# First attention of a four-layer kernel: row minimum and exponentials read straight from PSUM, causal mask added by TensorE

## The chip, the cores and the metric

One Trainium2 chip; the program runs on 8 of its cores at once, each with its own copy of the inputs and its own share of the second half's rows. The metric is the device time in microseconds of the slowest core. The profile is that of the slowest core of one profiled execution.

## What is computed

Four post-norm layers over x of shape (2, 1024, 128): causal attention with 16 heads of 64, an int8-quantised linear layer, a second causal attention with a ghost term in the softmax sum, and a gated feed-forward net with ternary weights. The change is in the first attention alone:

```python
q, k, v = (proj(wq), proj(wk), proj(wv))
scores = jnp.einsum('bhqd,bhkd->bhqk', q, k) * scale
causal = jnp.tril(jnp.ones((S, S), dtype=bool))
scores = jnp.where(causal, scores, -jnp.inf)
probs = jax.nn.softmax(scores, axis=-1)
out = jnp.einsum('bhqk,bhkd->bhqd', probs, v)
x = _layernorm(x + einsum(out, wo))
```

Each core computes this attention for one batch in full (8 tiles of 128 queries, 16 heads).

## The kernel before, in words

All engines walk one list of steps, PLAN, in the same order; each engine does its part of a step and waits on semaphores for the others. The list of the first attention comes from `first_heads` (L125 to L160). It has 32 rounds, four for each of 8 pairs of heads. In a round n both heads (e = 0, 1) of the pair are done for one BIG query tile (tile 7 - n % 4: 1024, 896, 768, 640 keys) and one LITTLE tile (tile n % 4: 128, 256, 384, 512 keys); together always 1152 columns. After three rounds (LAG) the value products of the round follow.

Numbers are kept as high and low parts so that TensorE's fast products add up to fp32 accuracy: a product of two values takes three matmuls (`three`, L647; `scores`, L786), and the probabilities go to the value product as fp16 high and low.

The work of a round on each engine, in the order of the plan:

- TensorE: BIG scores of both heads into `big0`, `big1` (two PSUM banks each; `scores`, L786, matmuls at L806); the items of the round; value products of head 0 of round n - 3 (`values`, L817; L813 to L815); LITTLE scores into `small0`, `small1` (banks 4 and 5); value products of head 1.
- Items prepare the next pair: in the pair's first round one `qkw` (transposed weights), in its second two `k`, in its third two `q`, in its fourth (first four pairs only) two `v` halves. Their results go to banks 4 and 5 in turn (HEAD_RING, L58): the same banks as the LITTLE scores, so `item` (L657) waits at L663 to L665 until the LITTLE scores of the round before are no longer needed. Every item is evacuated twice: ScalarE writes the high part (`evacuate`, L907, L908), VectorE then the low part (`rest`, L1035, L1036). In the last pair there are two `wo` items, evacuated by ScalarE alone. An extra `v` half goes to banks 6 and 7 in the first rounds.
- VectorE: row minimum of the BIG scores of head 0 (`negate`, L1111), then the rests of the items, then the minimum of head 1; the fp16 high parts of round n - 1's LITTLE probabilities (L1256); the two LITTLE minima; the normalisation of round n - 3 (L1149, L1150). `negate` is one fused instruction (L1121): it reads the scores from PSUM, adds the mask, multiplies by -1/8, writes the row as fp32 to `p_job` in SBUF and leaves the minimum in `neg_max`.
- ScalarE: high parts of the items; for BIG, head by head, an exponential of the row from `p_job` as fp16 into `hl_job` (L992) and one as fp32 in place (L994); for LITTLE the fp32 one alone.
- GpSimd: low part = fp32 exponential minus high part (L609), four a round, one round later in the plan.
- SyncE: two transposing DMAs a round, one a head, from `hl_job` to `pT_job` (L525), and loads: at the `wo` item of round 30 the 1.5 MB of the second attention's weights (L513 to L517).

Buffers: `p_job` has two slots a head, `hl_job` and `pT_job` three. `turned_of(n, e)` counts landed transposes, `lo_pool` GpSimd's results, `neg_done` minima, `exp_done` fp32 exponentials, `mx_done` finished scores. The scores of round n wait on `neg_done` of round n - 1 before they write the bank again (L797); the items wait on the same semaphore (L665).

Of the kernel before, what the change touches and what calls it, by code (L numbers as in the profile page):

```python
# [30 lines left out]
BF16 = mybir.dt.bfloat16  # L31
# [54 lines left out]
def count_of(n, size, e):  # L86

    return 4 * n + 2 * size + e + 1
# [146 lines left out]
def layers_kernel(nc, a, out):  # L235
    with ExitStack() as ctx:
# [100 lines left out]
        v_all = sb("v_all", [P, H, TB, VW], F16, att)  # L337
        mask = sb("mask", [P, S], BF16, att)
        tri = sb("tri", [P, P], F32, att)
# [116 lines left out]

        MASKS = 7
        CONSTS = 11

# [98 lines left out]
        def _(pool):  # L558
            made_here = [0]

            def ordered(ins):
# [11 lines left out]
                                            base=0, pattern=[[-1, P]], channel_multiplier=1))  # L573
            ordered(nc.gpsimd.memset(mask[:, 0:S - P], 0.0))
            ordered(nc.gpsimd.tensor_copy(mask[:, S - P:S], tri[:, :]))
            def largest(layer):
# [58 lines left out]
        def _(pe):  # L635
# [21 lines left out]
            def item(kind, w, who, ring):  # L657
# [5 lines left out]
                if bank in (4, 5) and scored[bank - 4]:  # L663

                    pe.wait_ge(neg_done, scored[bank - 4])  # L665
                if kind == "xT":
# [119 lines left out]
            def scores(n, size):  # L786

                p, m = n // 4, tile_of(n, size)
                side, keys = p % 2, (m + 1) * P
                if n % 4 == 0 and size == BIG:  # L790
                    after("q", p, 1)
                if n == 0 and size == BIG:
                    pe.wait_ge(consts, MASKS)
                for e in range(2):
                    if n:

                        pe.wait_ge(neg_done, count_of(n - 1, size, e))  # L797
                    free(*((2 * e, 2 * e + 1) if size == BIG else (4 + e,)))
                    if size == LITTLE:
                        scored[e] = count_of(n, size, e)  # L800
                for wq, wk, first, final in ((q_hi, k_lo, True, False), (q_lo, k_hi, False, False), (q_hi, k_hi, False, True)):
                    for lo in range(0, keys, BANK):
                        cols = max(min(BANK, keys - lo), 2 * P)
                        for e in range(2):
                            r = slice(e * D, (e + 1) * D)
                            last = mm((big, small)[size][e][:, lo:lo + cols], wq[side][r, m * P:(m + 1) * P],  # L806
                                      wk[side][r, lo:lo + cols], start=first, stop=final)
                            if final and lo + BANK >= keys:
                                last.then_inc(mx_done, 1)

# [65 lines left out]
            for step in PLAN:  # L876
# [14 lines left out]
                elif step == ("drain", 0):  # L891

                    pe.wait_ge(neg_done, FIRST_NEGS)
                elif step == ("heads_end", 0):
# [8 lines left out]
        def _(act):  # L903
# [6 lines left out]
            def item(kind, w, who, ring):  # L910
# [10 lines left out]
                elif kind in ("q", "k"):  # L921
                    p, half = w
                    evacuate((q_hi if kind == "q" else k_hi)[p % 2][:, half * BANK:(half + 1) * BANK], ps)
                elif kind == "a":
# [54 lines left out]
            for step in PLAN:  # L979
                if step[0] in ("item", "now"):  # L980
                    item(*step[1:])
                elif step[0] == "exp1":
                    _, n, size = step
                    m, columns = tile_of(n, size), columns_of(n, size)
                    for e in range(2):
                        place, bias = p_of(n, e)[:, columns], neg_max[:, e, m:m + 1]
                        act.wait_ge(neg_done, count_of(n, size, e))
                        if size == BIG:
                            if n >= 3:

                                act.wait_ge(turned_of(n, e), 16 * (n // 3))
                            nc.scalar.activation(hl_of(n, e)[:, columns], place, ACT.Exp, scale=-1.0,  # L992
                                                 bias=bias).then_inc(hi_act, 1)
                        nc.scalar.activation(place, place, ACT.Exp, scale=-1.0, bias=bias).then_inc(exp_done, 1)  # L994
                elif step[0] == "exp2":
# [25 lines left out]
        def _(dve):  # L1021
# [16 lines left out]
            def item(kind, w, who, ring, ps):  # L1038
# [12 lines left out]
                elif kind == "qkw":  # L1051
                    rest(qkT_lo[:, w[0] % 2, :], ps[:, 0:2 * P], qkT_hi[:, w[0] % 2, :])
                elif kind in ("q", "k"):
                    p, half = w
                    r = slice(half * BANK, (half + 1) * BANK)
                    rest((q_lo if kind == "q" else k_lo)[p % 2][:, r], ps, (q_hi if kind == "q" else k_hi)[p % 2][:, r])
                elif kind == "a":
# [53 lines left out]
            def negate(n, size, e):  # L1111

                m, columns = tile_of(n, size), columns_of(n, size)
                keys = (m + 1) * P
                if n == 0:
                    dve.wait_ge(consts, MASKS)
# [251 lines left out]
```

## Time and profile before

| what | us |
|---|---|
| median of 3 runs (434.82 to 437.65) | 435.37 |
| profiled execution | 437.41 |
| its span on the slowest core (core 7) | 435.6 |
| spans of the other cores | 428.6 to 434.5 |
| busy in the span: TensorE matmuls | 335.8 (77%) |
| VectorE | 297.4 (68%) |
| ScalarE | 284.8 (65%) |
| GpSimd | 224.0 (51%) |

The span runs from the first to the last instruction of a core. In views, PE is TensorE (PEld its weight loads), DVE is VectorE, ACT ScalarE, POOL GpSimd, SP SyncE (SPq its queue); L992 is line 992 of the kernel. PEclk is the granted clock of TensorE, 1.00 for full speed. A matmul's end is modelled.

### The profile page before, as it was taken

Reading aid. Unit: us, or ns where it says so; the run is one execution under the profiler, and the core shown is the slowest. Engines: PE = TensorE matmul, PEld = TensorE weight load, DVE = VectorE, ACT = ScalarE, POOL = GpSimd, SP = SyncE. Lnnn points to the kernel's source line nnn. Section 1 sums busy time; section 2 is a strip of 40 time slices with the busy share of each in tenths; the row PEclk is TensorE's granted clock in tenths of the full one; section 3 lists DMA queues with packets and bytes.
Section 4 is the critical chain, followed back from the end, with each engine's and each line's share of the span. In section 5 each row is a group of like instructions: output and inputs, shape, how many; then the busy total and the mean of one; then the engine's idle time right before and its main releaser. Section 6 shows DMA issues by size and latency. Waiting matters only on the chain.

```text
span 435.6 us, 10388 instructions; the slowest of 8 cores (428.6 to 435.6 us)
## 1 busy us (share of the span) xinstructions
PE 335.8 (77%) x3833; PEld 270.3 (62%) x3833; DVE 297.4 (68%) x786; ACT 284.8 (65%) x416; POOL 224.0 (51%) x187
## 2 busy tenths in 40 slices
PE   3677888878889879897549991175999999769583
PEld 2455666656667666676449991154776667568583
DVE  1687799958788978897715657855677777626542
ACT  2579699968989999997722143337677778516332
POOL 3018687874988987999930302004366667620000
PEclk9988899989999999998958995559899999858898
DMA  6424799999999999999998010082488878930000
GB/s 159 78 63 108 122 194 202 181 205 214 166 217 179 187 218 230 220 219 201 214 232 163 2 50 0 1 255 61 97 148 151 149 138 175 184 79 0 2 0 12
DMA packets 214385, 59.62 MB, mean 137 GB/s; under 512 B 203712, under 2 KB 212800, under 8 KB 214336
## 3 DMA queue, kind: packets, MB, share of 16 engines
q1 hardware_dynamic: 214336, 58.96, 72.7%
q8 instruction: 31, 0.51, 0.6%
q14 instruction: 18, 0.15, 0.1%
HBM read 8.48 MB, written 0.13 MB: 20 GB/s over the span
## 4 chain that ended last, share of the span: by engine, by line
PE 31%; DVE 19%; ACT 19%; DMA 13%; issue 10%; POOL 7%; DVEq 0%; SPq 0%; POOLq 0%; ACTq 0%
DMA pT_job<-hl_job 10%; POOL hl_job L609 5%; PE big L806 5%; ACT p_job L994 4%; ACT hl_two L1003 3%; ACT probs L1004 3%; ACT hl_job L992 3%; PE big L654 3%; DVE p_job L1121 3%; PE small L736 3%; ACT v_all L908 3%; DVE probs L1135 2%; DMA pT_two<-hl_two 2%; PE big L736 2%; PE small L648 2%
## 5 line engine op out<-in xcount | busy, mean ns | idle before, releaser
L609 POOL TENSOR_TENSOR hl_job<-p_job,hl_job 128x128 f16<-128x128 f32 (+7 forms) x128 | 160.4, 1288 | 40.1 <-DVE hl_job L1256 20.8
L994 ACT ACTIVATE p_job<-p_job,neg_max 128x128 f32<-128x128 f32 (+7 forms) x128 | 92.0, 763 | 0.8 <-DVE neg_max L1121 0.8
L622 POOL TENSOR_TENSOR hl_two<-probs,hl_two 128x1024 f16<-128x1024 f32 (+1 forms) x32 | 52.6, 1653 | 62.6 <-ACT probs L1004 30.9
L813 PE MATMUL av<-v_all,pT_job 128*128 128x65 f16 x576 | 61.6, 196 | 17.7 <-DMA pT_job<-hl_job 17.7
L813 PEld LDWEIGHTS av<-v_all,pT_job 128*128 128x128 f16 x576 | 53.8, 98 | 30.9 <-issue 28.8
L1121 DVE CUSTOM_DVE_ANT_0 p_job<-big,mask 128x1024 f32<-128x1024 f32 (+3 forms) x64 | 64.7, 1018 | 11.7 <-PE big L806 11.1
L992 ACT ACTIVATE hl_job<-p_job,neg_max 128x1024 f16<-128x1024 f32 (+3 forms) x64 | 62.9, 983 | 13.1 <-DMA pT_job<-hl_job 6.8
L814 PE MATMUL av<-v_all,pT_job 128*128 128x64 f16 x576 | 61.4, 197 | 0.0
L815 PE MATMUL av<-v_all,pT_job 128*128 128x65 f16 x576 | 61.2, 195 | 0.0
L815 PEld LDWEIGHTS av<-v_all,pT_job 128*128 128x128 f16 x576 | 54.5, 101 | 0.0
L814 PEld LDWEIGHTS av<-v_all,pT_job 128*128 128x128 f16 x576 | 54.3, 99 | 0.2
L1074 DVE SCALAR_TENSOR_TENSOR v_all<-av,v_scale,v_all 128x512 f16<-128x512 f32 x24 | 17.6, 749 | 23.8 <-ACT v_all L908 23.8
L1004 ACT ACTIVATE probs<-probs,neg_max 128x1024 f32<-128x1024 f32 (+1 forms) x32 | 29.1, 923 | 0.0
L1121 DVE CUSTOM_DVE_ANT_0 p_job<-small,mask 128x128 f32<-128x128 f32 (+3 forms) x64 | 28.6, 483 | 0.4 <-PE small L806 0.4
L806 PE MATMUL small<-k_lo,q_hi 64*128 64x256 f32 (+2 forms) x64 | 13.7, 413 | 18.8 <-DVE k_lo L1036 5.9
L813 PE MATMUL av<-v_all,pT_two 128*128 128x65 f16 x192 | 23.3, 204 | 6.3 <-DMA pT_two<-hl_two 4.3
L1256 DVE TENSOR_REDUCE hl_job<-p_job 128x128 f16<-128x128 f32 (+3 forms) x64 | 28.0, 478 | 0.0
L813 PEld LDWEIGHTS av<-v_all,pT_two 128*128 128x128 f16 x192 | 18.8, 103 | 12.1 <-issue 8.1
L1003 ACT ACTIVATE hl_two<-probs,neg_max 128x1024 f16<-128x1024 f32 x16 | 18.4, 1149 | 9.6 <-DVE neg_max L1135 5.3
L1135 DVE CUSTOM_DVE_ANT_0 probs<-big,slot_mask 128x1024 f32<-128x1024 f32 x16 | 19.5, 1218 | 6.6 <-PE big L650 6.6
L806 PE MATMUL big<-k_lo,q_hi 64*128 64x512 f32 (+2 forms) x128 | 22.2, 426 | 1.6 <-DVE q_lo L1036 1.6
L814 PE MATMUL av<-v_all,pT_two 128*128 128x64 f16 x192 | 23.1, 204 | 0.0
(321 smaller groups left out, 885.0 us busy)
## 6 DMA issues: line engine op xcount, KB each, us to landing
h_nat<-in_L_ffn_h_w SPq DMA_DIRECT2D x2, 1024.0 KB, 9.9
pT_job<-hl_job SPq DMA_TRANSPOSE x64, 5.0
w_qk<-in_L_attn_Wqkv_w SPq DMA_DIRECT2D x2, 512.0 KB, 8.4
w_nat<-in_L_ffn_w_w SPq DMA_DIRECT2D x3, 256.0 KB, 5.9
x_tok<-in_x SPq DMA_DIRECT2D x2, 256.0 KB, 3.9
w_qk<-in_L_attn_wq SPq DMA_DIRECT2D x8, 64.0 KB, 3.2
w_qk<-in_L_attn_wk SPq DMA_DIRECT2D x8, 64.0 KB, 4.0
w_vo<-in_L_attn_wv SPq DMA_DIRECT2D x1, 512.0 KB, 6.5
```

Source lines behind the costliest of these rows:

```text
L609: nc.gpsimd.tensor_tensor(hl_of(n, e)[:, WIDTH + columns.start:WIDTH + columns.stop], p_of(n, e)[:, columns], hl_of(n, e)[:, columns], ALU ...
L622: nc.gpsimd.tensor_tensor(part_of(h, m, 1), probs[:, h % 2, SLOT_KEYS[m]], part_of(h, m, 0), ALU.subtract).then_inc(pl_done, 1)
L806: last = mm((big, small)[size][e][:, lo:lo + cols], wq[side][r, m * P:(m + 1) * P], wk[side][r, lo:lo + cols], start=first, stop=final)
L813: mm(out, ph, v[:, 0:D + 1], start=start, stop=False)
L814: mm(out[:, 0:D], ph, v[:, D + 2:VW], start=False, stop=False)
L815: return mm(out, pl, v[:, 0:D + 1], start=False, stop=stop)
L992: nc.scalar.activation(hl_of(n, e)[:, columns], place, ACT.Exp, scale=-1.0, bias=bias).then_inc(hi_act, 1)
L994: nc.scalar.activation(place, place, ACT.Exp, scale=-1.0, bias=bias).then_inc(exp_done, 1)
L1003: nc.scalar.activation(part_of(h, 0, 0), place, ACT.Exp, scale=-1.0, bias=bias).then_inc(ph_act, 1)
L1004: nc.scalar.activation(place, place, ACT.Exp, scale=-1.0, bias=bias).then_inc(exp_done, 1)
L1121: nc.vector.tensor_tensor_reduce(out=p_of(n, e)[:, columns], in0=(big, small)[size][e][:, 0:keys], in1=mask[:, S - keys:S], scale=-SCALE, ...
L1135: nc.vector.tensor_tensor_reduce(out=probs[:, h % 2, SLOT_KEYS[m]], in0=(big, small)[m][h % 2][:, :], in1=masked, scale=-SCALE, scalar=-MA ...
```

## The change

- q is scaled by -1/8 when it is evacuated (high part by the scale of the ScalarE copy, low part by a fused multiply-subtract on VectorE), so PSUM holds minus the scaled scores.
- The mask becomes one 128x128 bf16 tile, +1e30 above the diagonal; after the three score products of a tile, one more matmul per head (identity times mask, bf16) adds it to the diagonal block in PSUM.
- VectorE's fused instruction becomes a plain minimum over PSUM that writes only `neg_max`.
- ScalarE takes the fp32 exponential out of PSUM into `p_job`. The fp16 high part of BIG rows is a ScalarE copy of that, after the exponentials of both heads.
- The PSUM banks of the scores are therefore free when the exponential is done: the waits of the next scores, of the items in banks 4 and 5 and of the drain at the end go from `neg_done` to `exp_done`. The wait for `p_job` (`lo_pool`) goes from VectorE to ScalarE.

```diff
@@ item (TensorE)
                 if bank in (4, 5) and scored[bank - 4]:
-                    pe.wait_ge(neg_done, scored[bank - 4])
+                    pe.wait_ge(exp_done, scored[bank - 4])
@@ scores (TensorE)
-                        pe.wait_ge(neg_done, count_of(n - 1, size, e))
+                        pe.wait_ge(exp_done, count_of(n - 1, size, e))
...
-                            last = mm((big, small)[size][e][:, lo:lo + cols], wq[side][r, m * P:(m + 1) * P],
-                                      wk[side][r, lo:lo + cols], start=first, stop=final)
-                            if final and lo + BANK >= keys:
-                                last.then_inc(mx_done, 1)
+                            mm((big, small)[size][e][:, lo:lo + cols], wq[side][r, m * P:(m + 1) * P],
+                                      wk[side][r, lo:lo + cols], start=first, stop=final and lo + BANK < keys)
+                for e in range(2):
+                    mm((big, small)[size][e][:, m * P:keys], ident_bf[:, :], mask[:, :], start=False,
+                       stop=True).then_inc(mx_done, 1)
@@ drain (TensorE)
-                    pe.wait_ge(neg_done, FIRST_NEGS)
+                    pe.wait_ge(exp_done, FIRST_NEGS)
@@ item q, k (ScalarE)
-                    evacuate((q_hi if kind == "q" else k_hi)[p % 2][:, half * BANK:(half + 1) * BANK], ps)
+                    evacuate((q_hi if kind == "q" else k_hi)[p % 2][:, half * BANK:(half + 1) * BANK], ps,
+                             scale=-SCALE if kind == "q" else 1.0)
@@ exp1 (ScalarE)
                     for e in range(2):
-                        place, bias = p_of(n, e)[:, columns], neg_max[:, e, m:m + 1]
+                        place, bias = (big, small)[size][e][:, 0:(m + 1) * P], neg_max[:, e, m:m + 1]
                         act.wait_ge(neg_done, count_of(n, size, e))
-                        if size == BIG:
-                            if n >= 3:
-                                act.wait_ge(turned_of(n, e), 16 * (n // 3))
-                            nc.scalar.activation(hl_of(n, e)[:, columns], place, ACT.Exp, scale=-1.0,
-                                                 bias=bias).then_inc(hi_act, 1)
-                        nc.scalar.activation(place, place, ACT.Exp, scale=-1.0, bias=bias).then_inc(exp_done, 1)
+                        if n >= 2:
+                            act.wait_ge(lo_pool, count_of(n - 2, LITTLE, e))
+                        nc.scalar.activation(p_of(n, e)[:, columns], place, ACT.Exp, scale=-1.0, bias=bias).then_inc(exp_done, 1)
+                    for e in range(2 if size == BIG else 0):
+                        if n >= 3:
+                            act.wait_ge(turned_of(n, e), 16 * (n // 3))
+                        act.wait_ge(exp_done, count_of(n, BIG, e))
+                        nc.scalar.activation(hl_of(n, e)[:, columns], p_of(n, e)[:, columns], copy).then_inc(hi_act, 1)
@@ item q (VectorE)
-                    rest((q_lo if kind == "q" else k_lo)[p % 2][:, r], ps, (q_hi if kind == "q" else k_hi)[p % 2][:, r])
+                    stt(out=q_lo[p % 2][:, r], in0=ps, scalar=-SCALE, in1=raw(q_hi[p % 2][:, r]), op0=ALU.mult,
+                        op1=ALU.subtract).then_inc(lo_done, 1)
@@ negate (VectorE)
-                if n >= 2:
-                    dve.wait_ge(lo_pool, count_of(n - 2, LITTLE, e))
-                nc.vector.tensor_tensor_reduce(out=p_of(n, e)[:, columns], in0=(big, small)[size][e][:, 0:keys],
-                                               in1=mask[:, S - keys:S], scale=-SCALE, scalar=-MASKED, op0=ALU.add,
-                                               op1=ALU.min, accum_out=neg_max[:, e, m:m + 1]).then_inc(neg_done, 1)
+                nc.vector.tensor_reduce(neg_max[:, e, m:m + 1], (big, small)[size][e][:, 0:(m + 1) * P], AX.X,
+                                        ALU.min).then_inc(neg_done, 1)
```

The setup on GpSimd makes the small mask in one instruction instead of two.

## Rows read from the trace of the kernel before

**Rows 1.** Stretches: limits, length, PE, PEld, DVE, ACT, POOL busy, PEclk, DMA share, GB/s.

```profile
94.00:98.00 4.00, 3.98 (x41) 3.18 (x42) 1.12 (x3) 2.74 (x4) 2.48 (x2) 0.57 1.14 258
...
117.00:140.60 23.60, 20.44 (x308) 16.06 (x307) 20.70 (x55) 21.91 (x32) 19.50 (x17) 1.00 1.06 213
```

**Rows 2.** Timeline of ScalarE, rounds 4, 15 to 20 and 28: start, us.

```profile
52.97 0.38 ACT L908 ACTIVATE qkT_hi<-small 128x256 fp32r<-128x256 f32 x1 [0.41 <-PE small L654]
...
122.86 1.38 ACT L908 ACTIVATE v_all<-small,v_scale 128x512 f16<-128x512 f32 x2 [0.33 <-PE small L650]
...
129.08 0.38 ACT L908 ACTIVATE qkT_hi<-small 128x256 fp32r<-128x256 f32 x1 [0.36 <-PE small L654]
...
134.74 1.05 ACT L908 ACTIVATE k_hi<-small 128x512 fp32r<-128x512 f32 x2
135.70 1.03 ACT L992 ACTIVATE hl_job<-p_job,neg_max 128x896 f16<-128x896 f32 x1
...
137.75 1.04 ACT L992 ACTIVATE hl_job<-p_job,neg_max 128x896 f16<-128x896 f32 x1
138.70 1.83 ACT L994 ACTIVATE p_job<-p_job,neg_max 128x896 f32<-128x896 f32 x3
140.59 1.29 ACT L908 ACTIVATE q_hi<-small 128x512 fp32r<-128x512 f32 x2
...
150.94 0.38 ACT L908 ACTIVATE qkT_hi<-small 128x256 fp32r<-128x256 f32 x1
...
196.69 1.15 ACT L992 ACTIVATE hl_job<-p_job,neg_max 128x1024 f16<-128x1024 f32 x1 [0.51 <-DVE neg_max L1121]
```

**Rows 3.** Timeline of VectorE, rounds 16 and 17.

```profile
131.34 0.08 DVE L1121 DVE_READ_ACCUMULATOR2_ANT neg_max<- 128x1 f32 x1
...
135.42 1.29 DVE L1036 TENSOR_TENSOR k_lo<-small,k_hi 128x512 fp32r<-128x512 f32 x2 [0.83 <-ACT k_hi L908]
136.63 1.08 DVE L1121 CUSTOM_DVE_ANT_0 p_job<-big,mask 128x896 f32<-128x896 f32 x1
137.63 0.08 DVE L1121 DVE_READ_ACCUMULATOR2_ANT neg_max<- 128x1 f32 x1
```

**Rows 4.** Groups of ScalarE by shape: count, busy us, mean ns, idle before.

```profile
L994 ACT ACTIVATE p_job<-p_job,neg_max 128x1024 f32<-128x1024 f32 x16 | 18.2, 1136 | 0.0
...
L994 ACT ACTIVATE p_job<-p_job,neg_max 128x256 f32<-128x256 f32 x16 | 7.2, 495 | 0.0
L908 ACT ACTIVATE y_hi<-av,y_bias 128x256 fp32r<-128x256 f32 x15 | 7.1, 474 | 17.3 <-PE av L650 17.3
...
L1007 ACT ACTIVATE q_lo<-bv_bc 128x1024 fp32r<-128x1024 f32 x1 | 1.0, 1048 | 0.0
```

**Rows 5.** Groups of VectorE by shape.

```profile
L1121 DVE CUSTOM_DVE_ANT_0 p_job<-big,mask 128x1024 f32<-128x1024 f32 x16 | 19.4, 1220 | 3.7 <-PE big L806 3.7
...
L1206 DVE TENSOR_REDUCE tops<-w_vo 128x1 f32<-128x1024 f32 x2 | 2.4, 1210 | 0.0
```

**Rows 6.** Line 744: ns min/median/max, first and last start.

```profile
L744 PE MATMUL big<-ident_bf,xq_bf x8: 265/311/314, 270.5 to 271.6; 128*128 128x128 bf16 x8
```

**Rows 7.** Timeline of TensorE, rounds 10, 15 and 32.

```profile
94.02 0.19 PE L813 MATMUL av<-v_all,pT_job 128*128 128x65 f16 x1 [2.50 <-DMA pT_job<-hl_job]
...
120.59 0.62 PE L806 MATMUL big<-k_lo,q_hi 64*128 64x512 f32 x4
...
121.40 0.52 PE L806 MATMUL big<-k_hi,q_hi 64*128 64x512 f32 x4
121.85 0.50 PE L648 MATMUL small<-wvT_lo,xT_hi 128*128 128x512 f32 x1
...
224.65 0.21 PE L813 MATMUL av<-v_all,pT_job 128*128 128x65 f16 x1 [4.83 <-DMA pT_job<-hl_job]
```

**Rows 8.** Timeline of SyncE's queue near the end of the first attention.

```profile
211.84 0.56 SPq L466 DMA_DIRECT2D w_vo<-in_L_attn_Wqkv_w  x1
...
217.52 17.68 SPq L525 DMA_TRANSPOSE pT_job<-hl_job  x6
```

More of the change, by code:

```diff
@@ L337, in layers_kernel @@
         v_all = sb("v_all", [P, H, TB, VW], F16, att)
-        mask = sb("mask", [P, S], BF16, att)
+        mask = sb("mask", [P, P], BF16, att)
         tri = sb("tri", [P, P], F32, att)
@@ L454, in half_of @@
             return (slice(0, D), slice(D, P)) if h % 2 == 0 else (slice(D, P), slice(0, D))
-        MASKS = 7
-        CONSTS = 11
+        MASKS = 6
+        CONSTS = 10
         @block.sync
@@ L573, in _ @@
                                             base=0, pattern=[[-1, P]], channel_multiplier=1))
-            ordered(nc.gpsimd.memset(mask[:, 0:S - P], 0.0))
-            ordered(nc.gpsimd.tensor_copy(mask[:, S - P:S], tri[:, :]))
+            ordered(nc.gpsimd.tensor_scalar(mask[:, :], tri[:, :], -1.0, None, ALU.mult))
             def largest(layer):
@@ L1052, in item @@
                     rest(qkT_lo[:, w[0] % 2, :], ps[:, 0:2 * P], qkT_hi[:, w[0] % 2, :])
-                elif kind in ("q", "k"):
+                elif kind == "q":
                     p, half = w
                     r = slice(half * BANK, (half + 1) * BANK)
-                    rest((q_lo if kind == "q" else k_lo)[p % 2][:, r], ps, (q_hi if kind == "q" else k_hi)[p % 2][:, r])
+                    stt(out=q_lo[p % 2][:, r], in0=ps, scalar=-SCALE, in1=raw(q_hi[p % 2][:, r]), op0=ALU.mult,
+                        op1=ALU.subtract).then_inc(lo_done, 1)
+                elif kind == "k":
+                    p, half = w
+                    r = slice(half * BANK, (half + 1) * BANK)
+                    rest(k_lo[p % 2][:, r], ps, k_hi[p % 2][:, r])
                 elif kind == "a":
@@ L1111, in negate @@
             def negate(n, size, e):
[L1113 to L1116, printed above, removed]
+                m = tile_of(n, size)
                 dve.wait_ge(mx_done, count_of(n, size, e))
-                if n >= 2:
-                    dve.wait_ge(lo_pool, count_of(n - 2, LITTLE, e))
-                nc.vector.tensor_tensor_reduce(out=p_of(n, e)[:, columns], in0=(big, small)[size][e][:, 0:keys],
-                                               in1=mask[:, S - keys:S], scale=-SCALE, scalar=-MASKED, op0=ALU.add,
-                                               op1=ALU.min, accum_out=neg_max[:, e, m:m + 1]).then_inc(neg_done, 1)
+                nc.vector.tensor_reduce(neg_max[:, e, m:m + 1], (big, small)[size][e][:, 0:(m + 1) * P], AX.X,
+                                        ALU.min).then_inc(neg_done, 1)
             def second_negate(h, m):
```

## Prediction, made before the changed kernel was run

> **What bounds the kernel now.** I read the stretches first, then the instructions of one round on each engine, then the groups by shape. The profiled execution took 437.41 us, 435.6 of them in the span; the median of the runs is 435.37, so I work out a difference on the trace and add it to the median. A measurement of this kernel can tell about 1% (4 us) from no change.
>
> The change touches the 32 rounds of the first attention, from about 18 to 221 us. In [rows 1] one pair of heads (four rounds, 23.6 us) holds 21.9 us of ScalarE, 20.7 of VectorE, 20.4 of TensorE and 19.5 of GpSimd: all are nearly full, so it is the order of the waits that matters. [Rows 2, 3] show the loop that sets the pace, in the round that evacuates two k items. Call T the start of the first evacuation (L908, 134.74). VectorE's two rests start at 135.42 and fill the time to 136.63; only then comes the minimum of the second head (the plan puts the rests between the two minima), done at 137.71 with its accumulator read. ScalarE takes it up at 137.75, T + 3.0. Until then ScalarE was busy with the two exponentials of the *first* head. What is left is fp16 exp, fp32 exp and two LITTLE exps, 137.75 to 140.53, and at 140.59 the next round's evacuation starts without a gap, because TensorE's item stood ready in its bank. So a round is 3.0 us up to the second minimum and 2.8 behind it, 5.85 in all. In the round with only the small qkw item the first part is 129.08 to 131.42, 2.3 us. DMA is the other limit at times: TensorE stood 2.50 us on a transpose until 94.02 [rows 7], and the last rounds end in a queue of them [rows 7, 8].
>
> **The change part by part.**
>
> *Prices on ScalarE.* [Rows 4]: an fp32 exponential with its bias operand takes 1136 ns at 1024 columns and 495 at 256, so 0.834 ns a column plus 0.28; the next one starts some 0.1 before its end (137.75 + 1.04 against 138.70). Issue to issue that is 1.04, 0.94, 0.83, 0.72 us for 1024 to 640 columns and 0.61, 0.51, 0.40, 0.29 for 512 to 128. The new high part is a copy without a bias: the one such row from SBUF, 1024 columns, took 1048, so 0.09 less; 0.95, 0.85, 0.74, 0.63. Bounds for its issue spacing: no gain at all (the exponential's price), or 0.14 less, as the k copies out of PSUM come 0.47 apart by the 1.05 for two. An exponential out of PSUM is not in the trace; the nearest row, an Identity with a bias operand over 256 columns, took 474 against 495: 0.02 less, and I take 0 of it (bounds: 0.05 dearer to 0.05 cheaper).
> The Trainium skill, "VectorE: DVE Perf Modes", section on the TRN2 errata, gives ScalarE a fixed 224 cycles from SBUF and 172 from PSUM, at 1.2 GHz 43 ns less where these rows show 21. By it each of the two exponentials in the loop below would be 0.04 shorter, about 2 us in all; no row here shows an exponential from PSUM.
>
> *VectorE.* 128 fused mask-and-minimum instructions become plain minima over PSUM. 1220 ns at 1024 columns becomes what a reduce costs, 1210 from SBUF [rows 5]; the accumulator read lies in the end of its instruction (137.63 to 137.71 [rows 3]), so its loss frees nothing. I take 0 (bounds 0.1 either way each). The q rest becomes a fused multiply-subtract of the same shape: 0 to 0.06 more. The wait for the GpSimd buffer moves from VectorE to ScalarE; GpSimd needs 19.5 us of a pair that becomes longer, so it does not bind.
>
> *TensorE.* 128 bf16 mask products of 128 columns. Eight bf16 transposes by the same identity start within 1.1 us [rows 6], so two cost 0.15 to 0.3 per score step: 0.3 to 0.6 of a round. TensorE has 3.2 us free in a pair of 23.6 and more in a longer one; it shows where the scores are next in line, counted as 0.15 there.
>
> *The waits.* Three things now cost time.
> (a) ScalarE issues exp of head 0, exp of head 1, copy, copy. It used to spend the wait for the second minimum on two exponentials of head 0; now it has only one (0.94 of the 2.0 us between 135.70 and 137.75), then stands for about 1.0. The displaced copy comes behind the second minimum, on the path.
> (b) A `q`, `k`, `v` or `qkw` item goes into bank 4 or 5, where the LITTLE scores sat. Its matmuls now wait for the LITTLE *exponential* of the round before, not for its minimum. On ScalarE that exponential is the last thing before this very evacuation, so the matmul (first evacuation 1.01 us after the start of its products, 121.85 to 122.86 in [rows 2, 7]; a qkw, two transposes, I put at 0.47) lies bare between them. Behind the waiting item on TensorE stand both value products and the LITTLE scores; VectorE's rests and, through them, its second minimum wait for it.
> (c) BIG scores wait for both BIG exponentials. These end at about T + 4.0, when TensorE has just done the second value product; covered, except in rounds without items, below.
>
> New round = second minimum + exp + two copies + LITTLE exps up to the one that frees the bank, to its end + 0.1 for the signal + fill. If the first item takes bank 4, head 0's LITTLE exp frees it; if bank 5, head 1's. Seven items in a pair make this alternate from pair to pair.
> - qkw round (BIG 1024): 2.34 + 1.04 + 1.90 + 0.39 + 1.1 = 6.8 (bank 5: 7.1); before 5.66, 129.08 to 134.74.
> - k round (896): 3.01 + 0.94 + 1.70 + 0.50 + 1.1 = 7.2 (7.6); before 5.85.
> - q round (768): 3.0 + 0.83 + 1.48 + 0.60 + 1.1 = 7.0 (7.5).
> - v round (640): 3.0 + 0.72 + 1.26 + 0.71 + 0.57 = 6.3, but TensorE is at its scores until 6.1 and fills the qkw then: 6.5 (6.9).
> A pair with v items is 27.5 or 29.1. Three of them (52.97 to 129.08, 76.1 us, the DMA stall included) become 29.1 + 27.5 + 29.1 = 85.7: **+9.5**.
> From pair 4 on the fourth round has no item, and q round plus that round took 140.59 to 150.94, 10.35. New: second exp done at 3.95, scores of 640 columns 1.33 (120.59 to 121.92 in [rows 7]) with mask to 5.6, two minima to 7.25, second exp to 8.1, and by (c) the next BIG scores only after the value product at 8.7, 1.8 long, then the qkw: 11.1. Pair: 6.8 + 7.2 + 11.1 = 25.1 or 25.8. Three of them, the last up to the first exponential of round 28 (129.08 to 196.69, 67.6): 25.1 + 25.8 + 25.7 = 76.6: **+9.0**.
> Rounds 0 to 3 wait on v items in other banks: **+1** (0 to 3). Rounds 28 to 31 have two wo items with no rest; their new loop, about 5.5, is no longer than GpSimd's five us and the two transposes, so 0.
> **Tail, -4** (0 to -7). Today SP's queue is behind: the 1.5 MB of loads that the wo item of round 30 releases start only at 211.84, 15.15 after round 28's first exponential, the transposes of round 29 behind them from 217.52, and TensorE takes those up at 224.65 [rows 2, 7, 8]. With longer rounds that queue is empty, and the loads go when the wo item is filled, some 10.4 after round 28's start (1.2 + 1.04 + 1.9 + 0.58 to the end of its LITTLE exps, 0.55 for the first wo item, 5.0 for round 29 by the prices above, 0.1 for the signal). That is 4.7 earlier; 4 is what I count.
> Sum: 9.5 + 9.0 + 1 - 4 = +15.5, 435.4 + 15.5 = **451 us**. All cheap ends (copies 0.05 cheaper, no start, tail -7): +9, 444. All dear ends (copies at the exponential's price, +5; start 3; tail 0; masks and q rests 3): +27, 462.
>
> **Rivals.**
> *ScalarE's work decides, faster.* ScalarE is the fullest engine; 64 copies at 0.09 to 0.14 less save 6 to 9 us, 128 exponentials at 0.02 some 2.6, and ScalarE's own waits on transposes move behind two more instructions: -12, **423**. It decides if TensorE gets the items filled before ScalarE comes to them. Against it: by the plan ScalarE reaches them straight from the exponential that frees the bank. The Trainium skill, "Perfetto Trace Analysis", section on identifying performance opportunities, says to relieve the engine with the highest occupancy first, which speaks for this rival. 0.08.
> *It cancels.* Tail and DMA relief of 7 to 10 us against a loss of 8 to 10, if only bank waits or only the stand before the second exponential shows: **436**. 0.08.
> *Slower still, by the clock.* TensorE's longer gaps let its granted clock fall. After the 2.50 us without work until 94.02 [rows 7] the clock was 0.57 from 94 to 98, mostly the 1.2 GHz level, against 1.00 in the pair from 117 [rows 1]; the new gaps are near 1 us. If half of the 28 rounds ran at the lower level, first fill (+0.45) and scores (+0.6) would add about 1 us each: **465**. 0.12.
>
> **How the numbers follow.** Forecast 0.72 (own range 443 to 459), clock 0.12, cancel 0.08, faster 0.08. The range is 440 to 464: it leaves out the faster case, half of the cancelling and half of the clock case. Slower by over 1%: 0.84; within 1%: 0.08; faster: 0.08.
>
> **What would show it.** Right: rounds of 6.5 to 7.6 us; item matmuls released by the p_job exponentials; ScalarE idle about 1 us before its second BIG exponential and 0.6 to 1.1 before the first evacuation; no ScalarE wait on transposes; the wo loads no longer late. Wrong: evacuations that follow the LITTLE exponentials without a gap, exponentials from PSUM well under 1.0 us at 1024 columns, or a clock below 0.9 in these rounds.

## The result, and the profile after

| what | before | after |
|---|---|---|
| median, same chip, 4 runs each, us | 435.73 (434.82 to 437.65) | 452.58 (452.53 to 453.26) |
| ratio to the kernel before, 95% interval | | 1.0384 (1.0347 to 1.0421) |
| profiled execution, us | 437.41 | 452.53 |
| span of its slowest core (core 7 in both), us | 435.6 | 450.7 |

The change costs 16.9 us by the medians and 15.1 by the spans. The page of after, its span and its engines:

```profile
span 450.7 us, 10511 instructions; the slowest of 8 cores (446.8 to 450.7 us)
...
PE 341.0 (76%) x3961; PEld 274.2 (61%) x3961; DVE 296.0 (66%) x658; ACT 276.2 (61%) x416; POOL 223.2 (50%) x186
```

ScalarE works 8.6 us less than before (284.8) and the kernel is slower: what grew is waiting. The stretches of after, one pair of heads each (columns as in [rows 1]):

```profile
53.46:82.16 28.70, 22.48 (x330) 17.43 (x327) 22.08 (x41) 21.10 (x32) 20.38 (x18) 1.00 0.85 175
82.16:109.54 27.38, 22.21 (x330) 17.37 (x327) 20.48 (x40) 21.09 (x31) 19.82 (x16) 1.00 1.05 176
109.54:138.23 28.69, 22.51 (x330) 17.46 (x327) 21.04 (x40) 21.10 (x32) 20.38 (x18) 1.00 0.86 170
138.23:162.42 24.19, 20.57 (x324) 16.33 (x321) 18.98 (x38) 19.77 (x30) 19.45 (x16) 1.00 0.91 189
```

Four rounds took 23.6 us in [rows 1], and the pair of rounds 12 to 15 took 24.1. A pair with v items now takes 28.7, 27.4, 28.7 by turns, at full clock, with no engine busier than 22.5 us of it. The timeline of ScalarE through one pair (answers to [rows 2]):

```profile
109.54 0.38 ACT L909 ACTIVATE qkT_hi<-small 128x256 fp32r<-128x256 f32 x1 [0.25 <-PE small L653]
...
116.56 1.28 ACT L909 ACTIVATE k_hi<-small 128x512 fp32r<-128x512 f32 x2 [1.05 <-PE small L649]
117.74 1.00 ACT L993 ACTIVATE p_job<-big,neg_max 128x896 f32<-128x896 f32 x1
119.67 1.01 ACT L993 ACTIVATE p_job<-big,neg_max 128x896 f32<-128x896 f32 x1 [0.93 <-DVE neg_max L1125]
120.57 1.78 ACT L999 ACTIVATE hl_job<-p_job 128x896 f16<-128x896 f32 x2
122.25 0.83 ACT L993 ACTIVATE p_job<-small,neg_max 128x256 f32<-128x256 f32 x2
124.13 1.28 ACT L909 ACTIVATE q_hi<-small 128x512 fp32r<-128x512 f32 x2 [1.05 <-PE small L649]
...
131.48 1.39 ACT L909 ACTIVATE v_all<-small,v_scale 128x512 f16<-128x512 f32 x2 [1.06 <-PE small L649]
...
138.23 0.38 ACT L909 ACTIVATE qkT_hi<-small 128x256 fp32r<-128x256 f32 x1 [0.53 <-PE small L653]
```

From one evacuation to the next these are rounds of 7.02, 7.57, 7.35 and 6.75 us. In the k round ScalarE stands 0.93 before the second head's exponential, and 1.05 between the end of the LITTLE exponentials (123.08) and the evacuation, where [rows 2] had no gap. The waits of after name both stands (window 50 to 215: engine, line, releaser, total us, times, longest us; `small L647` are an item's products, `big L805` BIG scores):

```profile
ACT p_job L993 <- DVE neg_max L1125: 21.2, 29, 1.3
...
PE small L647 <- ACT p_job L993: 8.3, 15, 0.8
...
PE big L805 <- ACT p_job L993: 6.2, 12, 0.7
...
ACT k_hi L909 <- PE small L649: 5.5, 6, 1.1
...
ACT q_hi L909 <- PE small L649: 5.2, 6, 1.1
```

The prices, by shape (answers to [rows 4, 5]):

```profile
L993 ACT ACTIVATE p_job<-big,neg_max 128x1024 f32<-128x1024 f32 x16 | 17.8, 1115 | 5.8 <-DVE neg_max L1125 5.8
...
L999 ACT ACTIVATE hl_job<-p_job 128x1024 f16<-128x1024 f32 x16 | 16.0, 1047 | 0.0
...
L1125 DVE TENSOR_REDUCE neg_max<-big 128x1 f32<-128x1024 f32 x16 | 19.4, 1219 | 5.5 <-PE big L809 5.5
```

The end of the first attention, on SyncE's queue (answers to [rows 8]):

```profile
227.60 0.56 SPq L466 DMA_DIRECT2D w_vo<-in_L_attn_Wqkv_w  x1
228.22 3.47 SPq L466 DMA_DIRECT2D w_qk<-in_L_attn_Wqkv_w  x2
231.79 18.48 SPq L525 DMA_TRANSPOSE pT_job<-hl_job  x6
```

The loads start 14.66 us behind round 28's first exponential (212.94), nearly as late as the 15.15 before.

Between these marks the time came as follows on the slowest core (us): start of round 4 +0.5 (53.46 against 52.97); rounds 4 to 15 +8.7 (84.77 against 76.1); rounds 16 to 27 +7.1 (74.71, from 138.23 to 212.94, against 67.6); behind round 28's first exponential -1.1 (the rest of the 15.1). The 76.1 before holds core 7's stands on transposes [rows 7]; six of the other cores took only 72.1 to 72.8 there, and after takes 84.7 to 84.8 on all eight. So the rounds lost 12 us or more, and on the slowest core the stands that vanished paid for a part.

### The profile page after: what moved, and what is told of

Read it like the earlier page. It is cut to its first block and busy times, and to the rows that moved or that the text cites. A ratio compares the mean times of both kernels' runs of the same rounds, so it can differ in the third digit from the quotient of the medians.

```text
span 450.7 us, 10511 instructions; the slowest of 8 cores (446.8 to 450.7 us)
## 1 busy us (share of the span) xinstructions
PE 341.0 (76%) x3961; PEld 274.2 (61%) x3961; DVE 296.0 (66%) x658; ACT 276.2 (61%) x416; POOL 223.2 (50%) x186
## 5 line engine op out<-in xcount | busy, mean ns | idle before, releaser
L1125 DVE TENSOR_REDUCE neg_max<-big 128x1 f32<-128x1024 f32 (+3 forms) x64 | 64.6, 1018 | 22.2 <-PE big L809 22.2
L993 ACT ACTIVATE p_job<-big,neg_max 128x1024 f32<-128x1024 f32 (+3 forms) x64 | 60.2, 953 | 22.1 <-DVE neg_max L1125 21.8
L814 PE MATMUL av<-v_all,pT_job 128*128 128x65 f16 x576 | 60.3, 194 | 11.6 <-DMA pT_job<-hl_job 11.3
L815 PE MATMUL av<-v_all,pT_job 128*128 128x64 f16 x576 | 60.3, 196 | 0.0
L816 PE MATMUL av<-v_all,pT_job 128*128 128x65 f16 x576 | 60.1, 194 | 0.0
L999 ACT ACTIVATE hl_job<-p_job 128x1024 f16<-128x1024 f32 (+3 forms) x64 | 53.6, 889 | 0.0
L993 ACT ACTIVATE p_job<-small,neg_max 128x128 f32<-128x128 f32 (+3 forms) x64 | 30.0, 523 | 0.6 <-DVE neg_max L1125 0.6
L1125 DVE TENSOR_REDUCE neg_max<-small 128x1 f32<-128x128 f32 (+3 forms) x64 | 28.1, 480 | 0.9 <-PE small L809 0.7
L805 PE MATMUL big<-k_lo,q_hi 64*128 64x512 f32 (+2 forms) x128 | 21.4, 408 | 8.3 <-ACT p_job L993 6.7
L805 PE MATMUL small<-k_lo,q_hi 64*128 64x256 f32 (+2 forms) x64 | 13.7, 411 | 16.9 <-DVE q_lo L1061 4.8
L1138 DVE CUSTOM_DVE_ANT_0 probs<-big,slot_mask 128x1024 f32<-128x1024 f32 x16 | 19.5, 1219 | 6.2 <-PE big L649 6.2
## 6 DMA issues: line engine op xcount, KB each, us to landing
h_nat<-in_L_ffn_h_w SPq DMA_DIRECT2D x2, 1024.0 KB, 10.4
```

What stands on the lines that cost most here:

```text
L814: mm(out, ph, v[:, 0:D + 1], start=start, stop=False)
L815: mm(out[:, 0:D], ph, v[:, D + 2:VW], start=False, stop=False)
L816: return mm(out, pl, v[:, 0:D + 1], start=False, stop=stop)
L993: nc.scalar.activation(p_of(n, e)[:, columns], place, ACT.Exp, scale=-1.0, bias=bias).then_inc(exp_done, 1)
L999: nc.scalar.activation(hl_of(n, e)[:, columns], p_of(n, e)[:, columns], copy).then_inc(hi_act, 1)
L1125: nc.vector.tensor_reduce(neg_max[:, e, m:m + 1], (big, small)[size][e][:, 0:(m + 1) * P], AX.X, ALU.min).then_inc(neg_done, 1)
```

## The experiments

Theories: **A**, the waits (a) and (b) of the prediction, each by its own price; **B**, wait (c) decides, BIG scores behind the BIG exponentials; **C**, TensorE's added mask products; **D**, loops that close behind one another in a round, so that a wait taken away uncovers another. In these experiments the kernel before ran at 439.4 to 440.8 us (medians), so each result is a ratio to the kernel before on the same chip, with a 95% interval. The kernel after was run there too:

> The changed kernel again, as the measure for the three kernels beside it: 1.035 to 1.042 of the kernel before on this chip by either theory.

Measured: 1.0354 (1.0292 to 1.0416).

A table for all that follow: round lengths (first evacuation to first evacuation) in the pair of rounds 12 to 15, from each trace's timeline of ScalarE.

| kernel | qkw | k | q | v | pair | ratio to before |
|---|---|---|---|---|---|---|
| before | 5.66 | 6.16 | 6.11 | 6.22 | 24.1 | 1 |
| after | 7.02 | 7.57 | 7.35 | 6.75 | 28.7 | 1.0354 (1.0292 to 1.0416) |
| E1 copy between | 6.96 | 6.94 | 6.81 | 6.45 | 27.2 | 1.0347 (1.0286 to 1.0408) |
| E2 LITTLE as before | 6.20 | 6.58 | 6.38 | 6.32 | 25.5 | 1.0159 (1.0098 to 1.0220) |
| E3 minima first | 6.69 | 6.55 | 6.34 | 6.43 | 26.0 | 1.0305 (1.0240 to 1.0370) |
| E4 both E2 and E3 | 8.00 | 6.39 | 6.29 | 6.33 | 27.0 | 1.0295 (1.0228 to 1.0362) |
| E5 BIG as before | 6.72 | 6.88 | 6.77 | 6.36 | 26.7 | 1.0234 (1.0166 to 1.0302) |
| E6 before, minima first | 7.86 | 5.92 | 6.17 | 6.25 | 26.2 | 1.0117 (1.0049 to 1.0184) |
| E7 no masks | 6.93 | 7.57 | 7.35 | 6.75 | 28.6 | 1.0360 (1.0286 to 1.0433) |
| E8 minima first in k, q, v rounds | 7.01 | 6.53 | 6.34 | 6.44 | 26.3 | 1.0128 (1.0084 to 1.0171) |

### E7: the masks alone

```diff
-                for e in range(2):
-                    mm((big, small)[size][e][:, m * P:keys], ident_bf[:, :], mask[:, :], start=False,
-                       stop=True).then_inc(mx_done, 1)
```

The kernel after without the 128 mask products; the first attention's causal mask is left out, and the last score product signals instead.

> The changed kernel without the 128 mask products on TensorE; this leaves the causal mask out of the first attention. Theory A: TensorE has room in most rounds; the products show only in the 0.3 us ahead of the BIG minima of rounds without items and ahead of the qkw items: 448 us (445 to 452). Rival B: the chain of BIG scores loses 0.3 us a round: 443. Rival C: 32 rounds at 0.57 us come back: 434 to 437.

Measured: 1.0360, rounds within 0.1 us of after's in the table, and rounds 4 to 7 a little longer (29.71 against 28.70, granted clock 0.94). C falls, nothing of the 4 us that A gave the masks shows, and the 0.15 a round that the prediction counted for them is at most 0.1.

### E5 and E2: the LITTLE half and the BIG half

E5 takes BIG rows back (fused minimum into `p_job`, two exponentials from there, scores released by the minimum) and keeps LITTLE rows in the new form; only wait (b) is left of the three. E2 is the reverse: (a) and (c) are left. Of each edit only the waits are shown.

```diff
 E5, scores (TensorE)
-                        pe.wait_ge(exp_done, count_of(n - 1, size, e))
+                        pe.wait_ge(neg_done if size == BIG else exp_done, count_of(n - 1, size, e))
 E2, item and scores (TensorE)
-                    pe.wait_ge(exp_done, scored[bank - 4])
+                    pe.wait_ge(neg_done, scored[bank - 4])
-                        pe.wait_ge(exp_done, count_of(n - 1, size, e))
+                        pe.wait_ge(neg_done if size == LITTLE else exp_done, count_of(n - 1, size, e))
```

> The changed kernel with the BIG rows as before the change: fused VectorE instruction with the mask, two exponentials from SBUF, banks free at the minimum, no mask product; LITTLE rows as changed, so that the wait of the items for the LITTLE exponentials is there alone. Theories A and D: a k round is 3.0 + 1.9 + 0.5 (0.9 from bank 5) + 1.1 = 6.5 to 6.9, qkw 6.6 to 6.9, q 6.4 to 6.9, v 6.2 to 6.3: 2 to 3 us a pair with v, about 2 without, some of it given back by DMA waits that vanish: ratio 1.018 to 1.026. Rival B (only the BIG scores' wait costs): 1.00.

Measured: 1.0234, inside what A gives. By the median of the eight cores of the profiled execution, rounds 4 to 27 take 150.3 us against 140.1 before (after 159.5). The waits of E5 (same window) show the one wait that is left, longer than in after:

```profile
PE small L648 <- ACT p_job L1004: 11.1, 14, 1.3
...
ACT k_hi L914 <- PE small L650: 5.5, 6, 1.1
```

> The changed kernel with the LITTLE rows as before the change: VectorE's fused instruction adds the mask, takes the minimum and writes the row to SBUF, ScalarE takes the exponential there, banks 4 and 5 are free at the minimum, and TensorE has no mask product for LITTLE. BIG rows stay as changed. Theory A: the items' matmuls are no longer bare, the round is second minimum + exp + two copies + two LITTLE exps: 5.8, 6.4, 6.4, 6.3 us against 6.5 to 7.0, 7.2 to 7.6, 6.9 to 7.4, 6.8 in the changed kernel, some 3 us a pair: 434 us (429 to 441). Rival B: 450 to 453, as the BIG wait is untouched. Rival C: half of the mask products go, 444.

Measured: 1.0159, about half of what A expected. (b) alone costs 2.3% (E5); taken out of the whole it returns 2.0% (1.0354 less 1.0159). The chain of work that ended last in E2 shows what closes behind it (start, us, what; round 9):

```profile
87.17 1.09 DVE neg_max L1141
...
88.29 1.02 ACT p_job L998
...
89.44 1.32 PE big L807 x12
...
90.98 0.29 PE small L648
...
92.48 0.63 DVE q_lo L1066
...
93.46 0.30 issue
93.77 0.95 DVE neg_max L1141
```

Read it downwards: second minimum, second exponential, then the next BIG scores, which had waited for it, then the item behind them on TensorE, VectorE's rest, the next second minimum: 6.60 us from 87.17 to 93.77. This is wait (c), in a round with items. The prediction called it covered there. In after the BIG scores stand for the exponentials as well, 0.36 to 0.66 us behind each qkw and k round (the 6.2 us of after's waits), but the item behind them then stands another 0.35 to 0.79 for the LITTLE exponential, so (c) costs nothing. With (b) gone it does; after's rounds in the table are 0.4 to 1.0 us longer than E2's.

Wait (c) is not all that A missed. By the median of the eight cores, rounds 4 to 27 take 148.8 us against after's 159.5, so 10.7 of the 18 us expected (3 a pair) did come back. Behind round 28's first exponential E2 takes 240.7 us against 236.8 in after and 238.5 in after's second run; on the slowest core round 29's products come 30.83 us behind it, against 27.56 in after. So a part of the gain is lost in the tail.

### E1: the copy moved back between the exponentials

```diff
                         nc.scalar.activation(p_of(n, e)[:, columns], place, ACT.Exp, ...).then_inc(exp_done, 1)
-                    for e in range(2 if size == BIG else 0):
+                        if size == BIG:
                             ...
                             nc.scalar.activation(hl_of(n, e)[:, columns], p_of(n, e)[:, columns], copy).then_inc(hi_act, 1)
```

> The changed kernel with one edit: ScalarE copies the high part of head 0 before the exponential of head 1 (exp, copy, exp, copy instead of exp, exp, copy, copy), so that the copy lies in the wait for the second minimum. Theory A (two bare waits: the second minimum, and the items behind the LITTLE exponentials): the copy starts some 0.1 us after its exponential has ended, the second exponential starts at T + 3.2 instead of T + 3.0, and one copy (0.63 to 0.85 us) leaves the path: 0.4 to 0.55 us a round gained in the 17 rounds with k, q or v items, 0.1 in the qkw rounds, some 0.5 lost in the rounds without items where the exponentials now follow each other: 444 us (440 to 449). Rival B (the BIG scores' wait for both BIG exponentials sets the pace): the second exponential is later in every round, so slower, 460 or more. Rival C (TensorE's added mask products are the loss, 0.57 us in each of 32 rounds): no change, 451 to 454.

Measured: 1.0347, no gain in the whole, which is the number of C (out by E7); B's 460 is out as well. The waits of E1 (same window) show the exchange:

```profile
PE big L805 <- ACT p_job L993: 12.0, 15, 1.4
...
ACT p_job L993 <- DVE neg_max L1125: 7.5, 12, 1.3
...
PE small L647 <- ACT p_job L993: 0.5, 2, 0.3
```

ScalarE's wait for the second minimum falls from 21.2 to 7.5 us and the items' for the LITTLE exponentials from 8.3 to 0.5. But the second exponential now comes behind a copy, and BIG scores wait for it 12.0 us instead of 6.2. The k and q rounds of the table still gain 0.63 and 0.54, as A had it; the qkw round gains 0.06. The pairs with v items gain 1.5, 0.7 and 1.5 us (27.15, 26.72, 27.16). The three pairs without lose 1.7 together (76.4 against 74.7), as much as one qkw round of theirs lost: 8.17 us against 6.40, where TensorE stood 1.31 for an exponential and its granted clock was 0.57 from 190.5 to 194.5. And round 4 starts at 55.70 instead of 53.46; in the first rounds the granted clock was 0.82 from 31.45 to 40.93, against 1.00 in the same round of after. So a part of (a) and (b) became (c), and the rest of the loss lies where the granted clock was low; what lowered it is open.

### E3, E6, E4: the second minimum ahead of the rests

```diff
-        steps += [("neg1", n, BIG, 0)] + [("rest",) + s[1:] for s in items] + [("neg1", n, BIG, 1)]
+        steps += [("neg1", n, BIG, 0), ("neg1", n, BIG, 1)] + [("rest",) + s[1:] for s in items]
```

This takes (a) out another way: VectorE does both minima, then the rests. E3 is after with it, E6 before with it, E4 is E2 with it.

> The changed kernel with one edit in the plan: VectorE takes the BIG minimum of head 1 right behind that of head 0, ahead of the rests of the items instead of behind them. Theory A: ScalarE no longer stands about 0.9 us before the second exponential in the k, q and v rounds (0.3 in the qkw rounds), and the wait for the items stays: rounds of 6.4 to 6.8 where they were 7.2 to 7.6: 436 us (431 to 443). Rival B: both exponentials and with them the next BIG scores come earlier by the same 0.9, so about the same time, 436; this run does not tell A from B, but either from C. Rival C: 451 to 454.

Measured: 1.0305, mostly missed, though the pair of the table gained 2.7 us, as expected. The next stretches of E3 show a pair that gained, one that did not, and the four microseconds in it that matter:

```profile
55.88:81.90 26.02, 21.54 (x330) 17.09 (x327) 21.88 (x41) 20.90 (x32) 19.11 (x16) 1.00 0.93 177
81.90:109.47 27.57, 22.91 (x330) 18.26 (x327) 20.93 (x40) 20.90 (x31) 20.15 (x17) 0.94 1.01 179
...
84.40:88.40 4.00, 3.95 (x43) 3.52 (x45) 2.19 (x6) 3.13 (x5) 3.36 (x3) 0.57 0.92 191
```

and TensorE's timeline in the qkw round of the second of them why:

```profile
84.45 0.45 PE L805 MATMUL small<-k_lo,q_hi 64*128 64x256 f32 x2 [1.77 <-DVE qkT_lo L1041]
```

In a qkw round the one rest comes before the LITTLE scores on which TensorE stands. Put behind both minima, it leaves TensorE 1.77 us without work; the granted clock is 0.57 for the next four microseconds, mostly the 1.2 GHz level, and that round takes 8.10 us instead of 6.45.

> Both earlier edits together on the changed kernel: LITTLE rows by the fused VectorE instruction, and both BIG minima ahead of the rests. Theory A in its first form (only the bare waits, added up): the gains of both, some 10 us and 3 us or more off the changed kernel: ratio to before 1.000 to 1.008. Theory D (loops that lie close behind one another; with the items' wait gone the loop second minimum, second exponential, BIG scores, items sets the pace at 6.2 to 6.6 us, and with that gone the loop rests, LITTLE scores, value product, BIG scores with mask, items at 6.2 to 6.6): hardly better than with the LITTLE rows alone: ratio 1.012 to 1.020.

> The kernel before with both BIG minima ahead of the rests. By theory A the first head's two exponentials covered the wait for the second minimum, so the order gives nothing in the k, q and v rounds; in the qkw rounds the rest and with it the LITTLE scores come 1.2 us later, 0.3 to 0.6 a pair: ratio 0.998 to 1.010. If the order alone were worth what it gave the changed kernel (0.9 us a round), 0.95.

Measured: E4 1.0295, worse than both theories, with qkw rounds of 7.9 to 8.0 us in five of six pairs; E6 1.0117, a little above its range, its v pairs at a clock of 0.93 to 0.94 and their qkw rounds 7.8 to 7.9. So this order has a price of its own. E8 was made to tell that price from the gain.

### E8: the same order, except in qkw rounds

```diff
+        second = [("neg1", n, BIG, 1)]
+        steps += [("neg1", n, BIG, 0)] + (second if i else []) + [("rest",) + s[1:] for s in items]
+        steps += [] if i else second
```

> The kernel after, with both BIG minima ahead of the rests in the rounds with k, q or v items, and the old order (minimum, rest, minimum) in the qkw rounds. Theory L (E3 lost its gain in its qkw rounds, where the rest came after both minima, TensorE stood 1.8 us and its granted clock fell): qkw rounds as in the kernel after, 6.5 to 7.1 us, k, q and v rounds as in E3's undisturbed pair, 6.4 to 6.55, no granted clock below 0.97 in the pairs; a pair with v items 25.8 to 26.4 (after: 27.4 to 28.7), time 1.020 to 1.026 of the kernel before. Rival (the order of minima and rests only moves one stand to another place in every round, as the fixed loops through both engines decide): 1.030 or more, pairs of 27 us or longer.

Measured: 1.0128, better than expected. The stretches of E8:

```profile
55.95:82.27 26.32, 21.97 (x330) 17.20 (x327) 22.16 (x41) 20.88 (x32) 19.08 (x16) 1.00 0.86 171
82.27:108.10 25.83, 21.74 (x330) 17.12 (x327) 20.89 (x40) 20.87 (x32) 20.09 (x17) 1.00 1.11 190
108.10:134.42 26.32, 21.99 (x330) 17.22 (x327) 21.11 (x40) 20.87 (x31) 20.03 (x17) 1.00 0.89 181
```

Full clock in all, v pairs 1.6 to 2.4 us shorter than after's: (a) was worth about that much. Rounds 4 to 27 take 150.2 us on the slowest core against E3's 154.4, so E3's qkw rounds cost it 4.2 us; 3.5 more of the 7.7 between the two spans lie behind round 28's first exponential, where the two plans are the same, and stay unexplained. In the table E8's k, q and v rounds are within 0.15 us of E4's, where (b) is gone as well: with (a) out, (b) costs hardly more in those rounds. Round 4 starts 2.5 us later than in after (55.95). The trace has it in round 3: TensorE stands 1.84 us there for VectorE's rest, and its granted clock is 0.57 from 50.4 to 54.4. E3's round 3 is alike (9.29 us, clock 0.82 over it, against 7.13 and 1.00 in after).

### E9, E10, E11: the tail

The loads that stand ahead of round 29's transposes on SyncE's queue, two of the three moved behind the last transpose:

```diff
                         load_values(1)
-                        for i in range(2):
-                            load(w_qk2[:, i, :, :], ..., qk2_in)
+                elif step == ("drain", 0):
+                    for i in range(2):
+                        load(w_qk2[:, i, :, :], ..., qk2_in)
```

E9 is after with this, E10 before with this, E11 after with this and E8's order.

> The kernel before with the same two loads moved behind the last transposes. By the queue theory round 29's transposes are issued some 5 us earlier (the two loads held the queue from 212.45 to 217.52), the value products of round 29 start 4 to 5 us earlier against round 28's first exponential (before: 27.96 behind it), time 0.988 to 0.992 of the kernel before: the forecast's tail term of 4 us, measured without the change. Rival (GpSimd or the DMA engines' throughput): 0.996 or more.

Measured: 0.9876 (0.9832 to 0.9919), faster than both kernels. The queue in E10:

```profile
213.81 0.57 SPq L466 DMA_DIRECT2D w_vo<-in_L_attn_Wqkv_w  x1
214.49 17.42 SPq L526 DMA_TRANSPOSE pT_job<-hl_job  x6
```

Round 28's first exponential starts at 197.68 there, so the transposes of round 29 begin 16.81 behind it instead of 20.83, and TensorE's products follow 24.01 behind instead of 27.96: 4.0 us, the size of the forecast's tail term.

> The kernel after, with 1.0 of the 1.5 MB of loads (both halves of w_qk2) moved on SP's queue from the wo item of round 30 to behind the last transposes of the first attention. This tests the tail term by itself. If the tail goes by what stands ahead of round 29's transposes on that queue: they are issued some 3.5 us earlier (the two loads held the queue from 228.22 to 231.79), TensorE's value products of round 29 start some 3 to 4 us earlier against round 28's first exponential (after: 27.6 behind it), and the time is 0.006 to 0.009 below that of the kernel after (1.0384 and 1.0354 of the kernel before): 1.027 to 1.031. Rival (GpSimd's low parts or the DMA engines' throughput set the tail, the place in the queue does not): 1.033 or more, the value products of round 29 still 27 us or more behind.

Measured: 1.0252 (1.0199 to 1.0305), a little better than expected, with a smaller shift than expected: transposes 16.43 behind instead of 18.85, products 25.57 instead of 27.56, so 2.0 us on the slowest cores. By the median of the eight cores the stretch behind round 28's first exponential fell by 4.0, from 236.8 to 232.8 us.

> The kernel after with E8's order of minima (in the rounds with k, q or v items) and E9's later loads, one in the rounds 4 to 27 and the start, the other behind round 28. Theory: the two lie one behind the other in time and so add, unlike E1, E2 and E3, which touch loops that close behind one another in the same round: 1.0128 less 0.0102 (E9's 1.0252 against 1.0354) = 1.003 of the kernel before, 0.998 to 1.008; rounds 4 to 27 as in E8 (55.95 to 206.15, 150.2 us), transposes of round 29 taken up on SP's queue some 16.5 us after round 28's first exponential. Rival (shorter rounds bring the queue of transposes back, as in the kernel before, and eat the gain): 1.010 or more.

Measured: 1.0139 (1.0087 to 1.0191), the rival's number, while its trace has what the theory wanted: rounds 4 to 27 in 150.25 us (56.13 to 206.38), transposes of round 29 at 14.75 behind round 28, products at 23.84. The span of its profiled execution is 440.5 us against 443.3 for E8. Its median is 443.26 on a chip that ran before at 439.85, E8's 446.33 at 440.81. In the traces the two add: by the median of the eight cores, rounds 4 to 27 take 150.3 us as in E8, and behind round 28's first exponential 233.5 against E8's 237.4. No return of the queue, the rival's cause, shows. Whether the gains add in the time stays open: by the ratios they do not.

## Why the prediction was right, and where it was not

**The pace loop, waits (a) and (b): right, in place and size.** Seven items in a pair make the first bank alternate, and the forecast rounds of 7.1, 7.6, 7.5, 6.9 and of 6.8, 7.2, 7.0, 6.5 came out as 7.02, 7.57, 7.35, 6.75 and 6.45, 7.22, 6.89, 6.82. The bare fill of 1.01 is 1.05 in the trace, the stand of about 1.0 is 0.93. Both waits are shown by experiments: E5 has (b) alone and pays 2.3%, E8 takes (a) out where it can and gets 2.3% back.
The Trainium skill, "Perfetto Trace Analysis", section "Optimization Strategy", says that the same gap repeating over a stretch, on an engine that should be saturated, can mean that there isn't enough SBUF or PSUM for the next tile. This trace agrees for PSUM: 0.7 to 1.05 us ahead of each of 12 k and q evacuations (10.7 us in the last two rows of after's waits), in banks that the LITTLE scores hold until their exponential has read them.

**Wait (c), "covered, except in rounds without items": right in its price, wrong in its place.** All 12 of after's stands of BIG scores lie in rounds with items, none in rounds without; they cost nothing because the item behind them stands 0.35 to 0.79 us longer, a margin that the forecast did not work out. By E1's and E2's rows (c) is a part of why removing (a) or (b) alone returned less than A's price. No run has (c) alone.

**Rounds 16 to 27: mis-sized, +9.0 forecast, +7.1 measured.** The qkw rounds in bank 4 took 6.40 to 6.45 where 6.8 was worked out, and two of the three q rounds with an itemless round behind them 10.52 and 10.85 where 11.1 was. Rounds 4 to 15 gave +8.7 for +9.5, the start +0.5 for +1. ScalarE no longer waits for transposes between 50 and 215, as forecast (3.2 us in three stands before, between 50 and 197).

**The tail: the step that failed.** "With longer rounds that queue is empty, and the loads go when the wo item is filled": -4 forecast, -1.1 measured. The item was evacuated at 223.63, 10.69 behind round 28's first exponential, as forecast (10.4), and the loads went out at 227.60, because SyncE stood in the two transposes of round 28. After's transposes in the window 224 to 226 (count, ns min/median/max, first and last start):

```profile
L525 SPq DMA_TRANSPOSE pT_job<-hl_job x2: 2616/2895/3174, 221.7 to 224.4; - x2
```

These two hold the queue 2.6 and 3.2 us, and the first could start at 221.7 only, when GpSimd had the LITTLE low part; GpSimd works without a gap there (timeline of after, window 205 to 245):

```profile
214.78 22.11 POOL L608 TENSOR_TENSOR hl_job<-p_job,hl_job 128x512 f16<-128x512 f32 x18 [0.82 <-DVE hl_job L1259]
```

The prediction named GpSimd's five us and the two transposes for the loop of rounds 28 to 31, but left both out of the time at which the loads go: it took the queue for empty once rounds were longer. Nor did the rest of the tail follow the queue as it assumed. Round 29's transposes were taken up 2.0 us earlier than before (18.85 behind, against 20.83), the products on them only 0.4 (27.56 against 27.96), because the first of these transposes held the queue 6.48 us and landed 8.6 after its issue, where it had been 4.91 and 7.0. What makes that one long is open: in E9, with two of the three loads gone from in front of it, it still held 6.30, and no run moves the third.

The loss was 3.2 us smaller than forecast in the start and the rounds, and the gain in the tail 2.9 smaller. The two nearly cancel, which is why 451 lies so near 452.6; that nearness is luck.

**Prices.** Minima 1219 (taken 1210 to 1220), copies 1047 (1048), two masks 0.28 us: right. The exponential out of PSUM takes 1115 ns where 1136 stood in [rows 4], 21 less, the gap of the nearest row. The Trainium skill, "VectorE: DVE Perf Modes", section on the TRN2 errata, has 52 cycles less from PSUM at 1.2 GHz, an estimate of 43 ns; here the measurement decides.

**The rivals.** *ScalarE's work decides* is out: 8.6 us less work on ScalarE, the fullest engine of [rows 1], and 16.9 more in time. The Trainium skill, "Perfetto Trace Analysis", section on identifying performance opportunities, says to relieve the engine with the highest occupancy first; these numbers go against it here. *It cancels* is out by the rounds. *The clock* did not come in after (1.00 in every pair), but it did in E3, E4 and E6, whose stands in qkw rounds are mostly 1.65 to 1.77 us, and in one pair each of E1 and E7 (0.94).

## What to carry to other kernels

Reading scores straight from PSUM saves instructions but keeps the bank until the slower reader is done; ask which transfer or product shares that bank and what stands behind it in its engine's order. Before a wait is taken out, write down the next loop through the same engines with its length: here the loop through the second exponential and the BIG scores (6.60 us in E2) lay 0.4 to 1.0 us a round behind after's. SyncE's queue here was held by each transpose, and by its wait for GpSimd, before the loads behind it could go; loads that nobody needs soon belong behind the transposes that somebody waits for: that alone gave 1.2% to the kernel before.

## Of the hardware, not expected

The two transposing DMAs of round 28 held SyncE's queue 2.6 and 3.2 us (row above), the first of round 29 held it 6.48, where the three loads of 512 KB between them held it 0.56 for the first and 3.47 for the other two together. Two transposes thus held what stood behind them from 221.7 to 227.6.

TensorE's granted clock fell to 0.57 for 4 us after the stand of 1.77 us in E3. In the same place of E3's pairs at full clock the stand was 1.72 and 1.73, and in E4 stands of 1.73 lie in pairs at 0.94. In E1 the clock fell to 0.57 after a stand of 1.31, while stands of 1.31 and 1.34 lie in its pairs at 1.00. What decides between them is open. After, whose longest stand in rounds 4 to 27 is 1.28 us, had 1.00 throughout.
